# A two-layer graph network on one core: score products in two PSUM pairs, every other product as a piece in two banks

**Profiler page.** How to read it: one execution, slowest core, us unless ns; L and a number is a source line. 1 busy time by engine, 2 the same in 40 slices (tenths; PEclk the granted TensorE clock), 3 DMA queues, 4 the chain that set the end, 5 groups by cost and what they waited for, 6 DMA issues and landing times.

```text
span 4183.1 us, 96399 instructions
## 1 busy us (share of the span) xinstructions
PE 3614.2 (86%) x34096; PEld 2982.6 (71%) x34096; DVE 3100.9 (74%) x6006; ACT 2351.7 (56%) x4100; POOL 1112.2 (27%) x568
## 2 busy tenths in 40 slices
PE   5799898898888989888898988989889898888976
PEld 4577677776767777677776777767677776777855
DVE  4877777777777777777777777777777777778762
ACT  3665555555555556555655555555555565556551
POOL 2312323122232322323222231322323223232212
PEclk8999999998999989999999999999999899999998
DMA  4131412314122231322313123141232313223101
GB/s 109 61 87 45 113 43 67 86 50 114 42 73 77 66 94 48 90 60 71 93 45 107 50 63 88 52 114 42 72 78 66 94 47 89 62 71 92 40 24 41
DMA packets 166316, 295.71 MB, mean 71 GB/s; under 512 B 25024, under 2 KB 75456, under 8 KB 165568
## 3 DMA queue, kind: packets, MB, share of 16 engines
q1 hardware_dynamic: 165568, 286.62, 24.6%
HBM read 169.09 MB, written 16.78 MB: 44 GB/s over the span
## 4 chain that ended last, share of the span: by engine, by line
PE 70%; DVE 13%; issue 11%; ACT 3%; DVEq 1%; DMA 1%; POOL 0%; SPq 0%; POOLq 0%; ACTq 0%
PE pG L953 15%; PE pT L1018 15%; PE pA L1034 13%; PE pB L1087 10%; PE ps L1006 10%; DVE pt L692 4%; PE pT L1076 3%; DVE sm L684 3%; PE pG L987 3%; DVE nmr L653 2%; DVE most L719 1%; ACT xf L477 1%; PE pB L1042 1%; ACT ot L465 1%; DVE hl L664 1%
## 5 line engine op out<-in xcount | busy, mean ns | idle before, releaser
L684 DVE CUSTOM_DVE_ANT_0 sm<-ps,bias 128x1024 f32<-128x1024 f32 x1024 | 1247.4, 1218 | 125.4 <-PE ps L1006 95.2
L453 ACT ACTIVATE sm<-sm,mn 128x1024 f32<-128x1024 f32 x1024 | 1182.5, 1155 | 201.1 <-DVE mn L684 155.9
L460 ACT COPY pt<-pT 128x512 f32<-128x512 f32 x1024 | 598.1, 584 | 1107.1 <-PE pT L1018 1107.1
L1018 PE MATMUL pT<-ident,sm 128*128 128x128 f32 x8192 | 1143.7, 284 | 43.5 <-issue 26.1
L1018 PEld LDWEIGHTS pT<-ident,sm 128*128 128x128 f32 x8192 | 968.9, 145 | 219.0 <-issue 128.0
L1006 PE MATMUL ps<-ks,qs 96*128 96x512 f32 x2048 | 788.8, 468 | 351.4 <-DVE mn L684 311.7
L692 DVE COPY pt<-pT 128x512 f32<-128x512 f32 x1024 | 704.2, 688 | 482.8 <-PE pT L1018 482.3
L379 POOL TENSOR_SCALAR gbias<-adj_half 128x512 bf16<-128x512 int32 x256 | 493.4, 1927 | 1357.1 <-DVE mn L797 1179.1
L364 POOL TENSOR_SCALAR bias<-adj_half 128x512 bf16<-128x512 int32 x256 | 492.9, 1925 | 1179.2 <-DMA adj_half<-in_adj_dram 900.7
L1006 PEld LDWEIGHTS ps<-ks,qs 96*128 96x128 f32 x2048 | 332.4, 202 | 440.0 <-DVE mn L684 382.2
L1034 PE MATMUL pA<-pt,v 128*32 128x128 f32 x16384 | 542.0, 288 | 26.7 <-DVE pt L692 21.6
(11 more groups left out here) (94 smaller groups left out, 3287.0 us busy)
## 6 DMA issues: line engine op xcount, KB each, us to landing
adj_half<-in_adj_dram SPq DMA_DIRECT2D x512, 256.0 KB, 2.8
ks<-parts SPq DMA_DIRECT2D x384, 128.0 KB, 2.4
qs<-parts SPq DMA_DIRECT2D x384, 128.0 KB, 2.5
xf<-in_x_dram SPq DMA_DIRECT2D x32, 512.0 KB, 5.7
x<-in_x_dram SPq DMA_DIRECT2D x16, 1024.0 KB, 5.6
out_dram<-x SPq DMA_DIRECT2D x128, 128.0 KB, 2.7
x<-in_L_gnn_Wq_dram SPq DMA_DIRECT2D x1, 256.0 KB, 2.8
x<-in_L_gnn_Wk_dram SPq DMA_DIRECT2D x1, 256.0 KB, 3.0
```

What stands on the lines that cost most here:

```text
L453: nc.scalar.activation(sm[:, ring(t), :], sm[:, ring(t), :], ACT.Exp, scale=-1.0, bias=mn[:, t:t + 1], accum_out=den[:, t:t + 1]).then_inc ...
L460: nc.scalar.copy(pt[:, t % HG, 0:NT // 2, :], pT[0][:, :].rearrange("p (m n) -> p m n", n=P)).then_inc(pt_made[0], 1)
L684: nc.vector.tensor_tensor_reduce(out=sm[:, ring(t), :], in0=ps[:, :], in1=bias[:, node, :], scale=1.0, scalar=3e38, op0=ALU.add, op1=ALU.m ...
L1018: last = nc.tensor.transpose(pT[c][:, j * P:(j + 1) * P], sm[:, ring(t), m * P:(m + 1) * P], ident[:, :])
```

**Old kernel.**

- median of 3 runs: 4178.92 us (4176.92 to 4185.07)
- profiled execution: 4184.89 us, span 4183.1 us
- granted TensorE clock, mean: 0.94
- TensorE matmuls busy: 3614.2 us, 86%
- VectorE busy: 3100.9 us, 74%
- ScalarE busy: 2351.7 us, 56%
- GpSimd busy: 1112.2 us, 27%
- mean DMA rate: 71 GB/s

**Task.**

```python
# x (16, 1024, 256) float32; adj (16, 1024, 1024) int32 of 0 and 1 here, diagonal 1
# layer 0: graph attention, 8 heads of 32
h = relu(layernorm(x))
Q, K, V = (h @ W.T + bias, split into heads)             # each (16, 8, 1024, 32)
scores = einsum('bhnd,bhmd->bhnm', Q, K) * 32 ** -0.5
attn = softmax(where(adj == 0, -inf, scores))
x = x + (concat of heads of einsum('bhnm,bhmd->bhnd', attn, V)) @ Wo.T + bo
# layer 1: four kinds of edge
h = relu(layernorm(x))
e_k = leaky_relu(einsum('bid,bjd->bij', h * a_k, h), 0.2)      # k = 0..3
scores = where(adj == k + 1, e_k, ...), NEG_INF where adj is 0
x = x + einsum('bij,bjd->bid', softmax(scores), h)
```

**Modification.** The banks of `pA` and `pB` become a second score pair: scores alternate between two pairs, and TensorE forms them three tiles ahead instead of two. Value products, row factors, the flag's sum and layer 1's value products become pieces that share the two `pG` banks with all others, and most pieces stand behind the tile's transposes; `pt` has a fifth slot that the value product and layer 1 take in turn, so that the value product of a group is issued after the next tile's transposes. Each value product is copied out alone (128x128), the row factors have a buffer of their own (`rb`). Layer 1 takes four tiles per row block, from tile 13 on. The test for other edge kinds becomes a ScalarE square with a sum in place of VectorE's maximum, the leaky function is one 1024-wide instruction in place of two, the next batch's x is loaded in quarters and earlier, with two quarters in `x1`, and layer 0's normalized input no longer shares a buffer with layer 1's. The diff, cut:

```diff
+FLAG = 13
+EDGE = 13
+AFTER_SUM = tuple(EDGE + 7 + 4 * t for t in range(8))
+MOST = (43, 46, 48, 51, 55, 58, 61)
 
 
 def background(earlier, later):
 
 
-    pieces = {s: [] for s in range(TILES)}
-    for n in range(4):
-        pieces[n].append(("value", n))
+
+    ahead = {s: [] for s in range(TILES)}
+    behind = {s: [] for s in range(TILES)}
+    for n, s in enumerate((2, 3, 4, 4)):
+        behind[s].append(("value", n))
+    ahead[HG + 1].append(("av", 0))
+    for g in range(1, GROUPS - 1):
+        behind[HG * g + HG].append(("av", g))
+    for quad in range(QUADS - 1):
+        behind[16 * quad + 16].append(("rows", quad))
     if earlier:
+        behind[0].extend((("av", GROUPS - 1), ("out", 0)))
+        behind[1].extend((("rows", QUADS - 1), ("out", 1)))
+        behind[2].insert(0, ("out", 2))
+        behind[3].insert(0, ("out", 3))
         for n in range(4):
-            pieces[n + 1].append(("out", n))
-            pieces[n + 9].append(("h", n))
+            behind[8 + n].append(("h", n))
         for t in range(NT):
-            pieces[14 + 3 * t].append(("edge", 2 * t))
-            pieces[15 + 3 * t].append(("edge", 2 * t + 1))
+            ahead[EDGE + 4 * t].append(("edge", 2 * t))
+            behind[EDGE + 1 + 4 * t].append(("edge", 2 * t + 1))
+        for t in range(NT):
+            behind[EDGE + 4 + 4 * t].append(("sum", t))
     if later:
-        for n in range(4):
-            pieces[48 + n // 2].append(("front", n))
-        for n, s in enumerate((50, 51, 52, 53, 59, 60, 62, 63)):
-            pieces[s].append(("qk", n))
-    return pieces
+        for n, s in enumerate((44, 45, 46, 46)):
+            (ahead if n == 1 else behind)[s].append(("front", n))
+        for n, s in enumerate((47, 49, 50, 51, 58, 59, 61, 62)):
+            behind[s].append(("qk", n))
+    return ahead, behind
 
 
 def in_order(pieces):
 
-    return [("qk", 6), ("qk", 7)] + [p for s in range(TILES) for p in pieces[s]]
+    ahead, behind = pieces
+    return [("qk", 6), ("qk", 7)] + [p for s in range(TILES) for p in ahead[s] + behind[s]]
+
+
+def place(t):
+
+
+    return 3 + t // HG % 2 if t % HG == 0 else t % HG - 1
+
+
+def edge_place(t):
+
+    return 3 + (EDGE // HG + t) % 2
...
-        ps = ctx.enter_context(nc.psum_tensor("ps", [P, N], F))
+        ps = [ctx.enter_context(nc.psum_tensor(f"ps{i}", [P, N], F)) for i in range(2)]
         pG = [ctx.enter_context(nc.psum_tensor(f"pG{i}", [P, HALF], F)) for i in range(2)]
         pT = [ctx.enter_context(nc.psum_tensor(f"pT{i}", [P, HALF], F)) for i in range(2)]
-        pA = ctx.enter_context(nc.psum_tensor("pA", [P, HALF], F))
-        pB = ctx.enter_context(nc.psum_tensor("pB", [P, HALF], F))
...
+            def load_adj(g, t, loaded, made=None):
                 for c in range(2):
                     sp.wait_ge(adj_used[c], loaded)
                     settle(sp)
+                    if made is not None:
+                        sp.wait_ge(most_made, made + c - 1)
+                        settle(sp)
...
+            def front_load(b):
+
+                sp.wait_ge(r_tr, QUADS * b + 2)
+                settle(sp)
+                load_xf(b + 1, 2)
+                sp.wait_ge(most_made, LOADS * (b + 1))
+                settle(sp)
+                load_xf(b + 1, 3)
+
+            def front_load_x1(b):
+                load_xf(b + 1, 0)
+                load_xf(b + 1, 1)
...
+                if t % HG and (t >= HG or not first):
                     act.wait_ge(av, GROUPS * b + t // HG)
-                nc.scalar.copy(pt[:, t % HG, 0:NT // 2, :], pT[0][:, :].rearrange("p (m n) -> p m n", n=P)
+                if t % HG == 0 and (t >= 2 * HG or not first):
+                    act.wait_ge(av, GROUPS * b + t // HG - 1)
+                if not first and t in AFTER_SUM:
+                    act.wait_ge(pv, NT * b - NT + AFTER_SUM.index(t) + 1)
+                nc.scalar.copy(pt[:, place(t), 0:NT // 2, :], pT[0][:, :].rearrange("p (m n) -> p m n", n=P)
                                ).then_inc(pt_made[0], 1)
 
-            def out_copy(b, quad):
-                act.wait_ge(r_tr, QUADS * b + quad + 1)
-                nc.scalar.copy(ot[:, quad // 2, HALF * (quad % 2):HALF * (quad % 2 + 1)],
-                               pA[:, :]).then_inc(o_copied, 1)
+            def out_copy(b, g, i, first):
+                hg, node = g // NT, g % NT
+                act.wait_ge(av, GROUPS * b + g + 1)
+                if g == FLAG:
+                    act.wait_ge(flag_mm, b + 1)
+                if g < NT and node % 2 == 0 and not first:
+                    act.wait_ge(o_mm, 4 * b - 4 + node // 2 + 1)
+                nc.scalar.copy(ot[:, hg, node * P:(node + 1) * P], pG[i][:, 0:P]).then_inc(o_copied, 1)
+
+            def most_kind(f, node, loaded, free=None, first=False):
+
+                for c in range(2):
+                    act.wait_ge(adj_in[c], 16 * (loaded + 1))
+                    if free is not None:
+                        act.wait_ge(l_masked, free)
+                    if not first:
+                        act.wait_ge(most_made, LOADS * f + 2 * node + c - 1)
+                    nc.scalar.activation(gbias[:, c * HALF:(c + 1) * HALF], adj_half[:, c, :], ACT.Square,
+                                         bias=mhalf[:, 0:1], scale=1.0,
+                                         accum_out=most[:, 2 * node + c:2 * node + c + 1]).then_inc(most_made, 1)
...
-                    out=sm[:, ring(t), :], in0=ps[:, :], in1=bias[:, node, :], scale=1.0, scalar=3e38,
+                    out=sm[:, ring(t), :], in0=ps[t % 2][:, :], in1=bias[:, node, :], scale=1.0, scalar=3e38,
...
+            def norm(b, quad, i):
+                dve.wait_ge(o_copied, GROUPS * b + 4 * quad + 4)
+                dve.wait_ge(r_tr, QUADS * b + quad + 1)
                 part = ot[:, quad // 2, HALF * (quad % 2):HALF * (quad % 2 + 1)]
-                nc.vector.tensor_tensor(part, pB[:, :], part, ALU.mult).then_inc(normed, 1)
-
-            def most_kind(node, loaded):
-
-                for c in range(2):
-                    dve.wait_ge(adj_in[c], 16 * (loaded + 1))
-                    nc.vector.tensor_reduce(most[:, 2 * node + c:2 * node + c + 1], adj_half[:, c, :], AX,
-                                            ALU.max).then_inc(most_made, 1)
...
+            def edge_leaky(o, t):
+                dve.wait_ge(l_masked, 2 * NT * o + 2 * t + 2)
+                nc.vector.tensor_tensor(mnm1[:, t:t + 1], mn1[:, 2 * t:2 * t + 1], mn1[:, 2 * t + 1:2 * t + 2],
+                                        ALU.min).then_inc(l_least, 1)
+                nc.vector.scalar_tensor_tensor(out=sm[:, RING, :], in0=sm[:, RING, :], scalar=SLOPE,
+                                               in1=sm[:, RING, :], op0=ALU.mult, op1=ALU.min).then_inc(leaky, 1)
+                dve.wait_ge(l_least, NT * o + t + 1)
+                nc.vector.scalar_tensor_tensor(out=mnl1[:, t:t + 1], in0=mnm1[:, t:t + 1], scalar=SLOPE,
+                                               in1=mnm1[:, t:t + 1], op0=ALU.mult, op1=ALU.min).then_inc(leaky, 1)
...
+                def product(kind, n, copied):
                     at = order.index((kind, n), 2)
+                    i = at % 2
                     if at >= 4:
                         released(b, order[at - 2])
                     else:
                         pe.wait_ge(qk_l, 8 * b + at + 5)
+                    if kind == "av":
+                        values(o if n == GROUPS - 1 else b, n, i)
+                        if n == FLAG:
+                            flag_sum(b, i)
+                    if kind == "rows":
+                        rows(o if n == QUADS - 1 else b, n, i)
                     if kind == "value":
-                        value(b, n, at % 2)
+                        value(b, n, i)
                     if kind == "out":
-                        out_product(o, n, at % 2)
+                        out_product(o, n, i)
                     if kind == "qk":
-                        qk(b + 1, n, at % 2)
+                        qk(b + 1, n, i)
                     if kind == "h":
-                        h_transposes(o, n, at % 2)
+                        h_transposes(o, n, i)
                     if kind == "edge":
-                        if n == 0:
-                            pe.wait_ge(normed, QUADS * b)
-                        if n == 2:
-                            pe.wait_ge(normed, QUADS * b + 1)
-                        if n == 13:
-                            pe.wait_ge(normed, QUADS * b + 2)
-                        edges(o, n, at % 2, general)
+                        edges(o, n, i, general, copied)
+                    if kind == "sum":
+                        edge_values(o, n, pG[i], (0, 1, 2, 3) if n == NT - 1 else (0,))
                     if kind == "front":
-                        front_transposes(b + 1, n, at % 2)
+                        front_transposes(b + 1, n, i)
 
                 for s in range(TILES):
```

(145 more changed lines are left out.)

309 lines of the change are left out of this document (145 added, 164 removed).

**Effect.**

| | before | after |
|---|---|---|
| median | 4181.99 us (4 runs, 4176.92 to 4186.47) | 3956.9 us (4 runs, 3950.71 to 3959.59) |
| span of the profiled execution | 4183.1 us | 3957.6 us |
| TensorE matmuls busy | 3614.2 us | 3524.4 us |
| TensorE idle (span less busy) | 568.9 us | 433.2 us |
| granted clock, mean | 0.94 | 0.96 |

A forecast was written before the change was run, and what follows sets the result against it. The prediction took TensorE, with its gaps, to bound the kernel: 4179 - 360 (waits) - 105 (clock) + 75 (new waits) = 3789, settled at 3800 us for VectorE's in-order stretches, range 3660 to 3960.

The forecast's parts named there:

- TensorE bounds the kernel, and its gaps are what there is to gain: Row-block stages: TensorE ends last, matmuls fill 3614.2 of 4183.1 us; largest gap before score product, 311.7 of 351.4 idle us.
- The waits for the masking and for layer 1's copy go away, up to 360 us: Before the score product and layer 1's transposes: TensorE's waits go, up to 312 + 48 = 360 us.
- What each of the two parts does: Second score pair overlaps masking with another tile's product, 312 us; value product no longer ahead of transposes, 48 us.
- The clock gives back 105 us, because the gaps go: Whole run at clock 0.94: full clock would shrink TensorE's work by about 6%, 210 us; half is counted, 105 us.
- ScalarE takes over the test for other edge kinds and has room: ScalarE takes VectorE's maximum reductions, estimate 256 x 587 ns, 150 us; at 2351.7 us busy it has room.
- VectorE is the next limit: In the two lower-clock stretches VectorE, busy 53.8 of 65 us, becomes the next limit, even with 162.4 us moved off.
- New waits of 75 us from the strict order of pieces in two banks: All pieces pass through two banks in strict order, each waiting for a ScalarE or VectorE evacuation: 75 us.

**Why the prediction was right in direction and too low in its centre.**

The change took the kernel from 4182.0 to 3956.9 us (ratio 0.9468). The main cause is the second score pair, which lets TensorE form the scores three tiles ahead, together with the value product's place behind the next tile's transposes. With the scores back in one pair, formed two tiles ahead, the kernel took 4190.0 us, and nothing was left of the gain; with the value product back ahead of the next tile's transposes, 4120.4 us; with both, 4393.8 us, 437 us over the changed kernel. TensorE's waits tell the same: its wait for the masking, ahead of the score product, fell from 311.7 to 79.9 us, and the 48.5 us that layer 1's transposes waited for a copy are gone. Against this stands a new wait of 147.2 us for ScalarE's copies, 5.8 us before.

The forecast was a sum: 360 us of waits gone, 105 us of clock, 75 us of new waits given back, 3789 us in all, settled at 3800. Measured by the same terms, 280 us of those waits are gone, the matmuls are 90 us shorter, and 141 us of new waits have come behind ScalarE.

- **TensorE bounds the kernel, and its gaps are what there is to gain: right.** Its idle time fell from 568.9 to 433.2 us. In two stretches of layer 1 it is now busy for 20.00 of 20 us.
- **The waits for the masking and for layer 1's copy go away, up to 360 us: right in kind, too large.** 280 us went; the sum took the masking's 312 us as gone in full, and 79.9 us are left.
- **What each of the two parts does: only in part right.** 312 us were put down to the second score pair and 48 us to the place of the value product; in the changed kernel they are worth 233 and 163 us. The second figure was read off one wait of TensorE for a copy. It missed that 64 matmuls ahead of the transposes leave ScalarE and VectorE without work: idle before their copies is 650.3 and 289.4 us in the changed kernel, and 1097.0 and 572.9 us with the value product put back alone. The 233 us were not TensorE's wait for the masking either, which grew from 79.9 to only 131.0 us when the pair was taken away. VectorE's wait for the scores grew, from 11.6 to 834.4 us. It was 95.2 us in the kernel before, which also had one pair. The new order puts most pieces between a tile's transposes and the next score product. That this makes the difference is read from the lists and was not tested by itself; what the second pair would be worth in the old order was not measured.
- **The clock gives back 105 us, because the gaps go: the size was near, the reason is not shown.** The same 34096 matmuls took 3614.2 us before and 3524.4 us after, 90 us less, and the mean granted clock rose from 0.94 to 0.96; by an estimate from stretches of 20 us the clock is 53 us of the 90. But with both parts undone TensorE was idle for 803.7 us, more than the 568.9 us before the change, and the granted clock was still 0.96. So the clock rose with other parts of the change, and with which of them stays open. That a gap can cost clock is seen: the eight transposes ahead of a gap of 2.36 us took 1.04 us at a granted clock of 1.00, and the eight behind it 1.94 us at 0.50. The Trainium skill, "TensorE: Matmul & The Clock Gate", section "What's actually happening", says that the array's clock is gated by how busy it has been and has two states; the trace agrees.
- **ScalarE takes over the test for other edge kinds and has room: this step failed.** Room was judged by its busy time, 2351.7 of 4183.1 us. But the squares stand in the same ordered list as the exponentials and copies that TensorE waits for, and each stands behind the transfer of its piece of adj. Leaving them out brought the kernel to 3812.7 us, 144 us less, and TensorE's wait for ScalarE's copies from 147.2 to 53.7 us. Kept in number and size but taken of a constant, so that there is no transfer to wait for, they left it at 3869.3 us: 88 of the 144 us are the wait, 57 the work. The sum had nothing for either. The size of the work itself, 150 us by the estimate, was near: ScalarE was busy for 167 us less without it.
- **VectorE is the next limit: not where it was forecast.** It was read as busy for 53.8 of 65 us in both stretches with a lower clock; the trace before has 53.79 us in one, at a clock of 0.87, and 45.84 us in the other, at 0.89. In the changed kernel TensorE waits longer for ScalarE (147.2 us) than for the masking (79.9 us). With the test back on VectorE, 143 us more of work (3037.8 us busy against 2894.7), the kernel took 3956.3 us, the same time. So moving the test is no part of the gain. This does not say that VectorE has room: with no test at all the kernel took 3812.7 us, so there, too, the test costs 144 us, of which part is again a wait for adj (81.1 us in VectorE's list). In the kernel before, VectorE took the same maxima without any such wait.
- **New waits of 75 us from the strict order of pieces in two banks: not settled.** Without the test TensorE still waited 53.7 us for ScalarE's copies. With both main parts undone the kernel is some 215 us over the kernel before; what of this is the two banks, the order of the pieces, the test's wait for adj, the single copies (256 of 265 ns) or the four tiles per row block was not taken apart, nor whether it costs as much beside the two main parts.

So the time came out 157 us above the forecast 3800 us, and 3 us under the upper end of the range. By the terms of the sum, 80 us of the waits stayed, the new waits were 66 us more than was counted for them, and the shorter matmuls gave 15 us less. Of the new waits, 94 us went when the test in ScalarE's list was left out; the sum had nothing for it.

The exponential at 1422.75 us started only when two squares were done, ahead of which ScalarE had stood idle for 1.55 us, waiting for a transfer of adj. The Trainium skill, "PSUM — Partial Sum Buffer", section "Engine vs sequencer instructions", says that the lists of ScalarE, VectorE and GpSimd are strictly first in, first out. The trace agrees. The transfer itself was late by SyncE's list: twelve copies of keys and queries were issued ahead of it, from 1408.75 to 1417.1 us. The Trainium skill, "Perfetto Trace Analysis", section "Matmuls", advises that independent groups of matmuls rotate through different PSUM banks, so that one is evacuated while the next is formed; the run with one score pair, which also forms the scores a tile later, bears it out, at 233 us.

**What to carry to other kernels.**

Ask of a product's place not only what it waits for, but which engines have nothing to do while it runs: the value product put behind the transposes was worth 163 us, where TensorE's own wait had shown 48 us. What a part is worth in the new kernel is not what it would be worth in the old one: with one score pair VectorE waited 834 us for scores in the new order and 95 us in the old. Free time in an engine's total is no licence to put work into its list that waits for a transfer; price such a move by what stands behind it in the list, in the stretch where it lands, and look what stands ahead of the transfer in the list that issues it. To undo a part in an experiment, restore the order of the lists: moving one wait by a tile, with the order left as it was, tested something else.

**What the runs showed of the hardware.**

A ScalarE square of 128x512 int32 into bf16 with a sum has a record of 715 ns and another of 190 ns for reading the sum; they overlap, so that the next instruction starts 0.70 to 0.72 us after the square. This compares with 581 ns for a plain 128x512 copy from PSUM; a 128x128 copy from PSUM takes 265 ns, so that four of them are 1060 ns against 587 ns for the one 512-wide copy of the kernel before.
